# A two-block routed FFN: code, turn and selection moved one slot ahead, the first tile normed alone, the last tile's distances divided between ScalarE and VectorE

**Profiler page.** One profiled execution on the slowest core, in us unless ns is written; L12 is line 12 of the kernel. 1 busy time (PEld: TensorE's weight loads), 2 busy tenths in 40 slices (PEclk: granted clock), 3 DMA queues, 4 the chain that ended last, 5 costly groups with the idle time before them and its releaser, 6 DMA issues.

```text
span 1885.0 us, 43980 instructions
## 1 busy us (share of the span) xinstructions
PE 1608.7 (85%) x15760; PEld 1415.0 (75%) x15760; DVE 1147.6 (61%) x5062; ACT 999.5 (53%) x3466; POOL 205.7 (11%) x247
## 2 busy tenths in 40 slices
PE   7876869999964899998647599999998998989988
PEld 3443569999964799998626488888888887888886
DVE  5995531111126223232286789898888898988873
ACT  4885123333322111111136677977878778877875
POOL 0000011111132211110240000000000000000000
PEclk9997579999975899999868699999999999999999
DMA  7000255555544577777360000000000000000000
GB/s 220 12 2 12 91 195 177 187 190 186 187 155 165 198 245 253 251 252 265 102 214 1 2 2 5 5 5 5 5 5 2 5 5 5 5 5 5 5 5 7
DMA packets 91022, 171.51 MB, mean 91 GB/s; under 512 B 7989, under 2 KB 43701, under 8 KB 90422
## 3 DMA queue, kind: packets, MB, share of 16 engines
q1 hardware_dynamic: 83990, 150.07, 23.6%
q0 software_dynamic: 6816, 18.62, 3.2%
HBM read 152.15 MB, written 16.52 MB: 89 GB/s over the span
## 4 chain that ended last, share of the span: by engine, by line
DVE 41%; PE 37%; ACT 7%; issue 3%; DMA 2%; POOL 1%; DVEq 0%; POOLq 0%; ACTq 0%
PE banks L1142 11%; PE banks L890 8%; PE banks L874 7%; DVE att L1693 5%; ACT weights L1645 5%; DVE att L1691 4%; DVE hs L1451 4%; DVE hs L1438 4%; PE banks L1167 4%; DVE weights L1702 4%; DVE ht L1441 3%; DVE hs L1446 3%; DVE hs L1433 2%; DVE weights L1492 2%; DVE att L1686 2%
## 5 line engine op out<-in xcount | busy, mean ns | idle before, releaser
L1557 PE MATMUL banks<-weights 128*128 128x256 f32 x1024 | 277.2, 419 | 38.6 <-DVE weights L1702 38.6
L1572 PEld LDWEIGHTS banks<-weights 128*128 128x128 f32 x2048 | 260.2, 200 | 8.5 <-issue 1.2
L1572 PE MATMUL banks<-weights 128*128 128x128 f32 x2048 | 260.2, 283 | 0.8 <-ACT weights L1309 0.8
L1557 PEld LDWEIGHTS banks<-weights 128*128 128x128 f32 x1024 | 201.6, 207 | 66.6 <-DVE weights L1702 40.3
L1598 PEld LDWEIGHTS banks<-att 128*128 128x128 bf16 x6144 | 211.2, 102 | 51.3 <-DVE att L1693 34.4
L1598 PE MATMUL banks<-att 128*128 128x32 bf16 x6144 | 217.3, 197 | 27.7 <-DVE att L1693 27.7
L1228 ACT ACTIVATE ht<-banks,bcol 128x128 f32<-128x128 f32 x156 | 44.4, 368 | 274.0 <-PE banks L1142 267.6
L942 ACT ACTIVATE ht<-banks,bcol 128x128 f32<-128x128 f32 x312 | 88.9, 368 | 186.0 <-PE banks L890 186.0
L1645 ACT ACTIVATE weights<-iotap,xg 128x128 bf16<-128x128 bf16 x512 | 152.8, 389 | 28.4 <-DVE xg L1534 28.4
L1645 ACT ACTIVATE weights<-iotap,iotag 128x128 bf16<-128x128 bf16 x512 | 152.8, 390 | 27.6 <-DVE iotag L1534 27.6
L1645 ACT ACTIVATE tokens<-iotap,iotag 128x128 bf16<-128x128 bf16 x512 | 152.8, 390 | 0.0
(11 more groups left out here) (241 smaller groups left out, 2498.7 us busy)
## 6 DMA issues: line engine op xcount, KB each, us to landing
weights<-in_w1T SPq DMA_DIRECT2D x39, 1024.0 KB, 5.0
weights<-in_W SPq DMA_DIRECT2D x39, 1024.0 KB, 6.4
weights<-in_W SPq DMA_DIRECT2D x47, 512.0 KB, 3.5
rows_out<-ys SPq DMA_DIRECT2D x78, 128.0 KB, 1.7
weights<-in_w2T SPq DMA_DIRECT2D x8, 1024.0 KB, 11.3
weights<-in_downT SPq DMA_DIRECT2D x4, 1024.0 KB, 5.6
weights<-in_up SPq DMA_DIRECT2D x4, 1024.0 KB, 9.6
weights<-in_xT SPq DMA_DIRECT2D x4, 512.0 KB, 4.2
```

Of the source, the lines that this page charges most:

```text
L1557: x = e.matmul(banks[:, B_OUT + i % 2, 0:D], m.hid[:, c, i % 2 * P:(i % 2 + 1) * P], m.up[:, c, :], start=(c == 0), stop=(c == NC - 1))
L1572: x = e.matmul(banks[:, b, h * P:(h + 1) * P], m.downT[:, c, (CQ * q + h) * P:(CQ * q + h + 1) * P], m.xnT[:, c, i * P:(i + 1) * P], start ...
```

**Starting point.**

| | us |
|---|---|
| median of 3 runs | 1888.09 (1883.74 to 1888.74) |
| profiled execution, time | 1886.2 |
| profiled execution, span | 1885.0 |
| PE, DVE, ACT busy | 1608.7, 1147.6, 999.5 |
| mean granted clock of PE | 0.900 |

**Reference program.**

```python
x_norm = x * rsqrt(mean(x * x) + eps) * norm_w
q = (x_norm @ wq).reshape(B, T, 8, 2, 128)
sim = einsum('bthpd,hkpd->pbthk', q, keys)            # 8 heads, 2 x 64 keys
s1, i1 = top_k(sim[0], 16); s2, i2 = top_k(sim[1], 16)
final_scores, pk = top_k(s1[:, None] + s2[None, :], 16)   # of 256 pairs
hidden = gelu(x_norm . expert_down[final_idx]) * relu(final_scores)
out = hidden . expert_up[final_idx]                   # rows of 4096 experts
```

**Modification.**

- Selection, turn and code one slot sooner: `TURN_AT` 4, the quotas shifted by one slot, the code behind slot 5's comparisons. Tile 0 has quotas of its own; the 24 steps of selection 1 ahead of code 0 go. Similarities of tile 1 are made between the turn and the second distances of tile 0.
- Groups of the norm are 1, 3, 4, 4, 4 tiles (`NORMED`). Similarities of tile 0 follow the first group. Tile 0's hidden blocks stand ahead of the last group's transposes on PE, its gelus between the last root and the last group's copies on ACT.
- The first half of each mix moves from DVE to ACT, one tile ahead. `mixb2` moves out of the region of `hid`.
- In tile 15, ACT makes 9 of the 16 differences of a step, and DVE compares the other 7 tokens one by one.

```diff
-    m.mixb2 = [m.hidf[:, 5120 + n * D:5120 + (n + 1) * D] for n in range(8)]
+    offs0 = carve(P * SUB // 2)
+    m.mixb2 = [a[:, n * D:(n + 1) * D] for a in (offs0, m.tokens4) for n in range(4)]
...
-TURN_AT = 5
-NEXT_QUOTA = (20, 20, 20, 3, 200)
-LATER_QUOTA = (0, 0, 0, 0, 0, 20, 20, 20)
-WEIGHTS_AT = (3, 5, 7, 8, 9, 10, 11, 12)
+TURN_AT = 4
+FIRST_QUOTA = (30, 30, 30, 200)
+NEXT_QUOTA = (20, 20, 3, 200)
+LATER_QUOTA = (0, 0, 0, 0, 20, 20, 20, 20)
+WEIGHTS_AT = (3, 4, 5, 6, 8, 10, 11, 12)
+NORMED = (0, 1, 4, 8, 12, 16)
+LAST_ACT = 9
...
 def norms_pe(e, m, s):
-        if i == 4 or i == 12:
+        if i == 1:
             for half in range(2):
-                similar_pe(e, m, s, i // 12, half)
+                similar_pe(e, m, s, 0, half)
+        if i == NORMED[-2]:
+            for q in range(NQ):
+                hidden_pe(e, m, s, 0, q)
...
 def norms_act(e, m, s):
+    def first_half(i):
+        mix_landed(e, s, i, 0, 1)
+        e.activation(m.att[:, i, :], m.mixb2[(2 * i) % 8], ACT.Copy, scale=m.gate[:, i, 0:1]).then_inc(s["half_mixed"], 1)
...
+    first_half(0)
     for i in range(NT):
+        if i + 1 < NT:
+            first_half(i + 1)
         e.wait_ge(s["mixed"], NT + i + 1)
...
-        if i % 4 == 0 and i:
-            group(i // 4 - 1)
-            if i == 4:
+        if i in NORMED[1:-1]:
+            g = NORMED.index(i) - 1
+            root(g)
+            turned(g)
+            if g == 0:
                 for half in range(2):
                     similar_act(e, m, s, 0, half)
-        if i == 13:
-            for half in range(2):
-                similar_act(e, m, s, 1, half)
-    group(NT // 4 - 1)
+    root(len(NORMED) - 2)
+    for q in range(NQ):
+        gelu_act(e, m, s, 0, q)
+    turned(len(NORMED) - 2)
...
 def norms_dve(e, m, s, own, selection):
-        mix_landed(e, s, i, 0, 1)
-        e.tensor_scalar(m.att[:, i, :], m.mixb2[(2 * i) % 8], m.gate[:, i, 0:1], None, ALU.mult).then_inc(*own.up())
-        e.wait_ge(own.sem, own.n)
+        e.wait_ge(s["half_mixed"], i + 1)
...
-        if i > 4:
+        if i >= 4:
             advance(selection, 10)
...
 def keyed_pe(e, m, s):
-    for q in range(NQ):
-        hidden(0, q)
     turn_over(0)
+    for half in range(2):
+        similar_pe(e, m, s, 1, half)
...
 def keyed_act(e, m, s):
-        for t in range(SUB):
+        for t in range(SUB if i + 1 < NT else LAST_ACT):
...
-    for q in range(NQ):
-        gelu(0, q)
     turn_over(0)
     place(0, 0)
+    for half in range(2):
+        similar_act(e, m, s, 1, half)
     place(0, 1)
...
 def keyed_dve(e, m, s, own, selections):
-        e.tensor_scalar(m.lo[n], m.offs[n], 0.0, None, ALU.is_equal).then_inc(s["lo_made"], 1)
+        far = SUB if i + 1 < NT else LAST_ACT
+        x = e.tensor_scalar(m.lo[n][:, 0:far], m.offs[n][:, 0:far], 0.0, None, ALU.is_equal)
+        for t in range(far, SUB):
+            x = e.tensor_scalar(m.lo[n][:, t, :], m.iota_lo, m.lo_off[i % 2][:, k * SUB + t:k * SUB + t + 1], 0.0,
+                                ALU.add, ALU.is_equal)
+        x.then_inc(s["lo_made"], 1)
...
-    advance(selections[1], 24)
...
             elif i + 1 < NT:
-                if k + 2 == NS:
-                    code_dve(e, m, s, own, i + 1)
                 spread(i + 1, k + 2 - NS)
+            if k == TURN_AT + 1 and i + 1 < NT:
+                code_dve(e, m, s, own, i + 1)
             if k < len(NEXT_QUOTA) and i + 1 < NT:
-                advance(selections[i + 1], NEXT_QUOTA[k])
+                advance(selections[i + 1], (NEXT_QUOTA if i else FIRST_QUOTA)[k])
```

More of the change, by code:

```diff
@@ L199, in memory @@
     m.xnT = carve(KD, TOK)
-    m.offs = [a.bitcast(BF16).rearrange("p (t a) -> p t a", t=SUB) for a in (carve(P * SUB // 2), m.tokens4[:, :])]
+    offs0 = carve(P * SUB // 2)
+    m.mixb2 = [a[:, n * D:(n + 1) * D] for a in (offs0, m.tokens4) for n in range(4)]
+    m.offs = [a.bitcast(BF16).rearrange("p (t a) -> p t a", t=SUB) for a in (offs0, m.tokens4[:, :])]
     m.iota_hi = m.iotag[:, :, :].rearrange("p j e -> p (j e)")[:, 0:NC * SET // 2].bitcast(BF16)
@@ L251 @@
 xb_turned xbt_copied h1_done h1_relu h2_done h2_relu y1_done ys1_ready bcol1_ready
-wkey_done wkey_copied scaled_n n_turned xn_ready
+wkey_done wkey_copied gates_set half_mixed scaled_n n_turned xn_ready
 sims_done sims_copied sims_taken picked parts_ready packs_ready packs_turned turn_copied coded lo_places lo_made hot_ready g_done weighed_hid
@@ L1302, in norms_act, with turned @@
         e.wait_ge(s[f"st_ys{n}"], 2 * 16 * YS_STORES[n])
-    def group(q):
-        root_act(e, s, m.rms[:, 4 * q:4 * q + 4], 3 + q)
-        for i in range(4 * q, 4 * q + 4):
+    e.wait_ge(s["gates_set"], 1)
+    def first_half(i):
+        mix_landed(e, s, i, 0, 1)
+        e.activation(m.att[:, i, :], m.mixb2[(2 * i) % 8], ACT.Copy, scale=m.gate[:, i, 0:1]).then_inc(s["half_mixed"], 1)
+    def turned(g):
+        for i in range(NORMED[g], NORMED[g + 1]):
             e.wait_ge(s["n_turned"], i + 1)
@@ L1311, in group, with root @@
             x.then_inc(s["xn_ready"], 1)
+    def root(g):
+        root_act(e, s, m.rms[:, NORMED[g]:NORMED[g + 1]], 3 + g)
+    first_half(0)
     for i in range(NT):
+        if i + 1 < NT:
+            first_half(i + 1)
         e.wait_ge(s["mixed"], NT + i + 1)
@@ L1317, in norms_act @@
         e.activation(m.ys[i % 2][:, :], m.att[:, i, :], ACT.Square, accum_out=m.ssq[:, i:i + 1]).then_inc(s["squared"], 1)
-        if i % 4 == 0 and i:
-            group(i // 4 - 1)
-            if i == 4:
+        if i in NORMED[1:-1]:
[3 more added lines that the diff above has]
+            if g == 0:
                 for half in range(2):
                     similar_act(e, m, s, 0, half)
-        if i == 13:
-            for half in range(2):
-                similar_act(e, m, s, 1, half)
-    group(NT // 4 - 1)
+    root(len(NORMED) - 2)
+    for q in range(NQ):
+        gelu_act(e, m, s, 0, q)
+    turned(len(NORMED) - 2)
 def norms_dve(e, m, s, own, selection):
-    e.tensor_copy(m.gate[:, :, :], m.top8[:, :, 0:TOPK])
+    e.tensor_copy(m.gate[:, :, :], m.top8[:, :, 0:TOPK]).then_inc(s["gates_set"], 1)
     def edges():
@@ L1341, in edges, with group @@
         e.wait_ge(own.sem, own.n)
[L1343 to L1347, removed]
+    def group(g):
+        span = slice(NORMED[g], NORMED[g + 1])
+        e.wait_ge(s["squared"], 2 * NT + NORMED[g + 1])
+        scale_sums_dve(e, s, m.rms[:, span], m.ssq[:, span], 1e-5, own)
+        invert_dve(e, s, m.rms[:, span], 3 + g, own)
+        for i in range(NORMED[g], NORMED[g + 1]):
             e.tensor_scalar(m.att[:, i, :], m.att[:, i, :], m.rms[:, i:i + 1], None, ALU.mult).then_inc(s["scaled_n"], 1)
@@ L1357, in norms_dve @@
                                ).then_inc(s["mixed"], 1)
-        if i % 4 == 0 and i:
-            group(i // 4 - 1)
-        if i > 4:
+        if i in NORMED[1:-1]:
+            group(NORMED.index(i) - 1)
+        if i >= 4:
             advance(selection, 10)
-    group(NT // 4 - 1)
+    group(len(NORMED) - 2)
 def norms_sp(e, m, s, io):
@@ L1539, in advance, with hidden_pe, gelu_act @@
         next(work, None)
+def hidden_pe(e, m, s, i, q):
+    banks = m.banks
+    k = NQ * i + q
+    b = B_HID + k % 2
+    if k == 0:
+        e.wait_ge(s["ld_down"], 16 * SPLIT)
+        e.wait_ge(s["wkey_copied"], 4)
+    e.wait_ge(s["xn_ready"], i + 1)
+    if k > 1:
+        e.wait_ge(s["gelu_done"], k - 1)
+    for h in range(CQ):
+        for c in range(KD):
+            x = e.matmul(banks[:, b, h * P:(h + 1) * P], m.downT[:, c, (CQ * q + h) * P:(CQ * q + h + 1) * P],
+                         m.xnT[:, c, i * P:(i + 1) * P], start=(c == 0), stop=(c == KD - 1))
+    x.then_inc(s["hid_done"], 1)
+def gelu_act(e, m, s, i, q):
+    banks = m.banks
+    k, slot = NQ * i + q, slice(i % 2 * P, (i % 2 + 1) * P)
+    e.wait_ge(s["hid_done"], k + 1)
+    if i > 1:
+        e.wait_ge(s[f"out{i % 2}_done"], NQ * (i // 2 - 1) + q + 1)
+    e.activation(m.hid[:, CQ * q:CQ * (q + 1), slot], banks[:, B_HID + k % 2, :].rearrange("p (c t) -> p c t", c=CQ),
+                 ACT.Gelu).then_inc(s["gelu_done"], 1)
 def keyed_pe(e, m, s):
@@ L1559, in outputs @@
         x.then_inc(s[f"out{i % 2}_done"], 1)
[L1561 to L1574, removed]
     def turn_over(i):
@@ L1592, in spread @@
         if tokens[0] == 0:
+            if step == 0:
+                e.wait_ge(s["xn_ready"], NT)
             e.wait_ge(s["hot_ready"], step + 1)
@@ L1612, in keyed_pe @@
             if i + 1 < NT:
-                hidden(i + 1, k)
+                hidden_pe(e, m, s, i + 1, k)
                 if k == TURN_AT:
@@ L1623, in keyed_act @@
     banks = m.banks
[L1625 to L1634, removed]
     def place(i, k):
@@ L1640, in place @@
         if step == 0:
+            e.wait_ge(s["mixed"], 2 * NT)
             e.wait_ge(s["iotax_ready"], 1)
@@ L1667, in keyed_act @@
             if i + 1 < NT:
-                gelu(i + 1, k)
+                gelu_act(e, m, s, i + 1, k)
```

**Effect.**

| | before | after |
|---|---|---|
| median, us | 1886.13 (1883.74 to 1888.74, 4 runs) | 1843.59 (1839.39 to 1846.25, 4 runs) |
| profiled execution: time, span | 1886.2, 1885.0 | 1842.99, 1841.6 |
| DVE, PE, ACT busy | 1147.6, 1608.7, 999.5 | 1150.8, 1587.8, 991.9 |

Between the spans of the two profiled executions 43.4 us went, where the sum had 35. The other 1 us is no term of the sum: for the step from the profiled execution to the median the forecast added 1.9, and for the changed kernel that step is 0.6. DVE's work is nearly what it was; its waits went.

What follows compares the result with a forecast made beforehand. DVE was taken to bound the fourteen stretches, 49.15 us of work per tile plus a 4.51 us wait for ACT. Start and tile 0 +2, stretches -28, last tile -9 gave -35: median about 1853 us, range 1828 to 1873.

Steps and rivals of the forecast that it cites:

- the sum: Whole kernel: +2 - 28 - 9 = -35 us against the profiled execution, bounds -62 and -17.
- The steady stretches: Fourteen stretches, code 1 to code 15: 4.51 us gap closes, a 2.5 us stall opens; gain 28, bounds 19 and 44.
- Between 1.35 and 3.13 I take 2.5: DVE's new stall per tile behind PE's turn: 1.35 us at full clock, 3.13 at half clock, 2.5 taken.
- the forecast's signs of being wrong: A turn PE reaches late, ACT not free when the code ends, or DVE waiting for PE at the weighs.
- 7.55: Steady tiles: us from the end of selection until DVE's L1691 of slot 5 can start, PE turning at 2.4 GHz.
- Tail: Code 15 to the end: ACT makes 9 of 16 distances; 52 us instead of 61.4, gain 9, bounds 4 and 11.
- Tile 0: Code 0 to code 1: 70.8 us against 63.85, loss 7, bounds 3 and 8.
- First tile, code 0: Norm stage up to code 0: PE done at 999.7 instead of 1004.8; gain 5 us, bounds 2 and 10.
- Full clock: Rival for the steady tiles: PE turns at full clock, +2 - 44 - 9, median 1837 us; chance 0.16.
- The change that "only moves" the gap: Rival: DVE's full 4.5 us gap moves to step 7 of the same tile, ACT reaching `turn_over` late; 1881 us; chance 0.07.
- the late turn: Rival: PE comes to the turn late, all of it landing before step 7; stall 7.1, +37, 1918 us; chance 0.07.

Runs made afterwards that it cites:

- The experiment: Changed kernel with tile 1's similarities back in the norm stage and 24 steps of selection 1 ahead of code 0: 1832.44 us.
- the first four experiments: Changed kernel with one edit each: turn copy behind step 7's distances, 1821.34 us; slot 4's hidden block twice, 1834.47; slot shift undone, 1872.54; last tile not shared, 1853.35.
- the run with the group of four: Changed kernel with tiles 0 to 3 normed as one group again, tile 0's similarities behind tile 3's turn: 1846.98 us.
- the doubled block: Changed kernel with PE making the hidden block of slot 4, ahead of the turn, twice: 1834.47 us.
- the kernel with the two gains and no doubling: Changed kernel with ACT's turn copy behind step 7's distances, tile 1's similarities in the norm stage and 24 selection 1 steps ahead of code 0: 1805.39 us.
- the gelus moved: Changed kernel with tile 0's hidden products ahead of tile 8's turn on PE and its gelus between tiles 9 and 13 on ACT: 1846.09 us.
- the copy late: Changed kernel with ACT's copy of the turn behind the distances of step 7 instead of in front: 1821.34 us.

**Why the prediction came out as it did.**

- *The steady stretches.* The mechanism was forecast and is there: the 4.51 us gap closes, a new wait opens one slot earlier behind PE's turn, PE idles 2.81 us ahead of it in eleven tiles (3.0 forecast), the short wait is 1.27 (1.35 forecast). The term that was mis-sized is "Between 1.35 and 3.13 I take 2.5": the mean is 25.7/14 = 1.84. Two sizes are in it. I took the 3.0 us to slow nearly two turns in three, as the 2.77 slowed PE in all fourteen tiles; six of fourteen are slow. And I took a slow turn as the last one of before, at half clock throughout; here the clock comes back within five of the six (1.89, 1.56, 0.33), and the wait is 2.6, not 3.13. Together 0.66 us a tile, 9 us by the waits; 7.5 by the windows, as the two waits for PE at the weighs (3.0) were not in the sum and the work came out 0.06 a tile shorter. A wait of that kind was one of the forecast's signs of being wrong; it came in two tiles. (In the forecast, 7.55 is 2.31 + 0.43 + 4.81, from the first distance's start to L1691's; with the 4.7 that it names the sum is 7.44.)
- *Tail.* 50.5 for 52 forecast. A step takes 3.31 on DVE and 3.34 on PE, as reckoned (3.2 and 3.4). DVE's rows of one step:

```profile
1812.10 0.46 DVE L1716 TENSOR_SCALAR att<-tokens 128x1152 bf16<-128x1152 bf16 x1
1812.47 1.23 DVE L1718 TENSOR_SCALAR att<-iotap,iotag 128x128 bf16<-128x128 bf16 x7
1813.61 0.96 DVE L1722 TENSOR_TENSOR att<-att,xg 128x1536 bf16<-128x1536 bf16 x1
```

Seven small comparisons are 1.14 from start to start, 0.163 each (0.15 forecast). The estimate from the Trainium skill's fixed term ("VectorE: DVE Perf Modes", the section on the TRN2 errata), 0.19 each with DVE as the bound and 1 us lost, is not borne out: each lasts 0.25 here, but in a row they overlap, and the 1 us was not lost. What the forecast lacked is the clock: 0.94 in the tail before, 1.00 now, and the outputs behind the last step, which "stay" in the forecast, last 1.7 less, about the whole difference.
- *Tile 0.* 70.76 for 70.8. Selection 1 ends 59.2 after code 0 (59), the code 11.5 after that (11.7). So the size came out as walked through. The experiment shows that a gain of 4 in this stretch was to be had with another order.
- *First tile, code 0.* 4.0 sooner for 5. The stage ahead ended 2.25 later in this execution (ACT's first copy at 926.84 for 924.59), so the norm stage itself gained 6.2; in the first four experiments, which have the same norm stage, it is 4.1 to 5.9 against this one execution of before. Selection 0 ends at 991.3 and is not last, and six hidden blocks stand behind the last root: as written. That they take 13.78 (13.6 reckoned) is partly luck, as they take 12.3 to 13.7 in those four. The last root came 4.0 sooner behind ACT's first copy, where the forecast had 2 (1.8 to 2.3 in those four). What the forecast missed, by the run with the group of four, is how the first tile alone helps: by letting DVE select before the later mixes.
- *The rivals.* Full clock happened in eight tiles of fourteen, so the measured gain of the stretches (35.5) lies between the forecast's 28 and this rival's 44. The change that "only moves" the gap and the late turn did not occur: ACT waits 67.0 us in all for the fourteen turns, and PE comes to it early in all fourteen.

**What to carry to other kernels.**

When a step is moved sooner, look at what stands behind its wait on each engine's queue: a copy that nobody needs yet cost 22 us here by its place alone. Where TensorE's clock fell in an idle just ahead of a step on the critical chain, work put into that idle paid for itself, useful (the similarities) or not (the doubled block, 1.8 us a tile); try it, and compare from code to code. And measure a stage from an event of its own: ACT's first copy in the norm stage moved by up to 8 us from one profiled execution to another (921.5 to 929.6), with the same code ahead of it, as much as the edits that were to be judged.

**What was not expected of the hardware.**

Eleven turns of the change come after the same idle time, 2.81 or 2.82 us; seven run whole at 2.4 GHz and four start at 1.2, and towards the end slow and whole ones alternate (51.83 and 50.56 from code to code). With the doubled block, where the idle is 1.29 us or less, none of fourteen is slow. In the kernel with the two gains and no doubling, six turns follow 2.00 to 2.02 us of idle: three are whole, and in three the clock falls within the turn. One of each (its PE rows):

```profile
1446.52 1.07 PE L1619 MATMUL banks<-iotap,ybias 128*128 128x128 bf16 x16 [2.01 <-DVE weights L1545]
1447.42 1.52 PE L1621 MATMUL banks<-iotag,weights 128*128 128x128 bf16 x16
...
1496.02 1.07 PE L1619 MATMUL banks<-iotap,ybias 128*128 128x128 bf16 x16 [2.01 <-DVE weights L1545]
1496.92 1.06 PE L1621 MATMUL banks<-iotag,weights 128*128 128x128 bf16 x16
```

With 2.6 us two of five are slow there; in before, 1.93 had touched one. Nor is a longer idle sure to slow a turn: one is whole after 3.07 us (the gelus moved), and with the copy late the turn after 3.91 starts at 2.4 GHz and falls behind its first sixteen products. What picks the slow ones among equal idles stays open. Five of the change's six slow turns start at 1.2 GHz and end at 2.4; the sixth, after 3.08 us, is slow throughout, as was the last one of before.
